# Attention with mixed adapters on one core: query and key parts copied on chip into the score stacks, with a rebuilt start

**Trace summary.** One profiled execution on the slowest core, in us unless ns is written; L12 is line 12 of the kernel. 1 busy time (PEld: TensorE's weight loads), 2 busy tenths in 40 slices (PEclk: granted clock), 3 DMA queues, 4 the chain that ended last, 5 costly groups with the idle time before them and its releaser, 6 DMA issues.

```text
span 178.2 us, 3769 instructions
## 1 busy us (share of the span) xinstructions
PE 149.3 (84%) x1245; PEld 92.9 (52%) x1246; DVE 129.0 (72%) x320; ACT 115.8 (65%) x281; POOL 111.6 (63%) x154
## 2 busy tenths in 40 slices
PE   5839726398888959999999999999999999998770
PEld 1515411196546546665766666666665656655220
DVE  2886868135887976887969797886989889895201
ACT  3135990007886728797977979797867757678640
POOL 7929992068794978979678696965743404134033
PEclk9996995559999969999999999999999999999998
DMA  2842599993768390678595958769496674010100
GB/s 61 226 169 62 150 267 206 232 251 97 177 178 179 73 213 14 120 181 181 136 185 156 233 107 199 142 159 199 117 221 156 117 149 91 4 31 4 33 29 29
DMA packets 28709, 24.64 MB, mean 138 GB/s; under 512 B 3530, under 2 KB 25298, under 8 KB 28690
## 3 DMA queue, kind: packets, MB, share of 16 engines
q1 hardware_dynamic: 28048, 24.39, 59.6%
q10 hardware_dynamic: 610, 0.01, 0.2%
q0 software_dynamic: 32, 0.00, 0.0%
HBM read 15.87 MB, written 8.39 MB: 136 GB/s over the span
## 4 chain that ended last, share of the span: by engine, by line
POOL 34%; issue 30%; DMA 12%; DVE 7%; PE 6%; SPq 5%; ACT 4%; POOLq 1%; ACTq 0%; DVEq 0%
POOL z L316 6%; POOL result L344 6%; POOL summed L353 6%; POOL normed L336 5%; POOL rest L327 5%; DMA parts_dram<-parts 4%; DMA stack<-parts_dram 3%; DMA ids_col<-in_L_ffn_ids_dram 3%; POOL parts L329 3%; DVE nmax L649 2%; PE out_ps L776 2%; SPq L235 2%; PE qk_ps L851 2%; SPq L194 2%; DVE bn L558 2%
## 5 line engine op out<-in xcount | busy, mean ns | idle before, releaser
L649 DVE TENSOR_REDUCE nmax<-max_ps 128x2 f32<-128x512 f32 x128 | 82.2, 674 | 20.3 <-PE max_ps L789 20.0
L454 ACT ACTIVATE probs<-exp_ps 128x512 f32<-128x512 f32 x128 | 72.8, 593 | 24.4 <-PE exp_ps L805 23.7
L789 PE MATMUL max_ps<-stack 96*128 96x256 bf16 x256 | 51.2, 283 | 14.0 <-DMA stack<-parts_dram 7.3
L805 PE MATMUL exp_ps<-stack 98*128 98x256 bf16 x256 | 48.9, 274 | 1.9 <-ACT probs L454 1.7
L789 PEld LDWEIGHTS max_ps<-stack 96*128 96x128 bf16 x256 | 19.4, 98 | 40.5 <-DVE nmax L649 13.9
L336 POOL TENSOR_TENSOR normed<-att,rden 128x256 f32<-128x256 f32 x16 | 9.9, 620 | 44.2 <-DVE rden L684 44.2
L820 PE MATMUL out_ps<-probs,values 128*32 128x256 f32 x512 | 34.3, 385 | 0.7 <-ACT probs L454 0.7
L805 PEld LDWEIGHTS exp_ps<-stack 98*128 98x128 bf16 x256 | 24.1, 98 | 9.2 <-ACT probs L454 5.5
L316 POOL TENSOR_SCALAR z<-x_flat,mean_var,rstd 128x128 f32<-128x128 f32 x28 | 22.8, 820 | 9.2 <-DVE rstd L580 9.1
L677 DVE STREAM_TRANSPOSE att<-out_ps 128x512 f32<-128x512 f32 x16 | 11.5, 717 | 16.1 <-PE out_ps L820 16.1
L820 PEld LDWEIGHTS out_ps<-probs,values 128*32 128x32 f32 x512 | 13.4, 109 | 13.0 <-issue 3.8
(11 more groups left out here) (93 smaller groups left out, 145.2 us busy)
## 6 DMA issues: line engine op xcount, KB each, us to landing
parts_dram<-parts SPq DMA_DIRECT2D x16, 384.0 KB, 4.9
stack<-parts_dram SPq DMA_DIRECT2D x15, 384.0 KB, 4.6
stack<-parts_dram SPq DMA_DIRECT2D x15, 256.0 KB, 5.2
stack<-parts_dram SPq DMA_DIRECT2D x17, 128.0 KB, 5.5
out_dram<-result SPq DMA_DIRECT2D x16, 128.0 KB, 4.9
x_flat<-in_L_attn_x_dram SPq DMA_DIRECT2D x1, 768.0 KB, 7.8
x_flat<-in_L_attn_x_dram SPq DMA_DIRECT2D x1, 640.0 KB, 8.0
x_flat<-in_L_attn_x_dram SPq DMA_DIRECT2D x2, 256.0 KB, 3.2
```

The source lines that it names most:

```text
L454: nc.scalar.activation(probs[:, u, :, :], exp_ps[u % 2][:, :, :], ACT.Exp, scale=SCALE)\
L649: nc.vector.tensor_reduce(nmax[:, n % 2, u * TT:(u + 1) * TT], max_ps[u % 2][:, :, :], AX.X, ALU.max, negate=True).then_inc(max_done, 1)
L789: last = nc.tensor.matmul(max_ps[u % 2][:, t, :], stack[0:STACK, s, 0, u, t * P:(t + 1) * P], stack[0:STACK, s, 1, u, :], start=True, stop ...
L805: last = nc.tensor.matmul(exp_ps[u % 2][:, t, :], stack[:, s, 1, u, t * P:(t + 1) * P], stack[:, s, 0, u, :], start=True, stop=True)
```

**Timings so far.**

| | before |
|---|---|
| time, median of 3 runs | 177.47 us (177.01 to 179.58) |
| the profiled execution's own time | 180.02 us |
| span of the profile | 178.2 us |
| PE busy | 149.3 us (84%) |
| VectorE busy | 129.0 us (72%) |
| ScalarE busy | 115.8 us (65%) |
| GpSimd busy | 111.6 us (63%) |
| DMA queue of SyncE | 28048 packets, 24.39 MB, 59.6% of 16 engines |

**Computes.**

```python
x = L0_attn_x                                       # (16, 256, 128)
xn = _layernorm(x)
# _L0_attn_ref(xn, Wq, bq, Wk, bk, Wv, bv, gamma, beta), H = 8, dk = 16:
xn2 = (xn - mean) * rsqrt(var + 1e-5) * gamma + beta
q, k = (xn2 @ Wq + bq), (xn2 @ Wk + bk)             # to (B, H, S, 16)
v = xn2 @ Wv + bv                                   # to (B, H, S, 128)
p = softmax(q k^T / sqrt(16))
att = (p v).reshape(S, B, D, H).sum(-1).reshape(B, S, D)
# _L0_ffn_ref(xn, W, b, ids, weights):
ffn = sum_k weights[k] * (xn @ W[ids[k]]^T + b[ids[k]])
out = x + att + ffn
```

**Change tried.** The parts no longer go through DRAM. Each of the six parts of a batch is copied by its own DMAs, twelve of 64 KB per batch, straight from the tile of parts to the places in the stack that use it, most on SyncE's queue and half of the first batch's on ScalarE's. The first batch is split by VectorE straight from PSUM, the second by GpSimd. The start-up phase is put into another order on every engine: tokens come in five groups instead of four, adapters are loaded from two queues, z of batches 3 and 4 is made by ScalarE, the weights' scaling moves to ScalarE, the mixing diagonals to one GpSimd instruction, the sum of the value weights to VectorE. Queries and keys run 4 batches ahead in the loop instead of 6. The loop begins with 10 heads of scores done and grows that lead to 14; statistics of 20 token tiles lie in the loop (12 before), and the Newton iteration for roots runs twice in it (once before).

```diff
 P = 128
 EPS = 1e-5
-LEAD_PROJ, LEAD_VALUES = 6, 1
-LEAD_SCORES = 14
-STACKS, SCRATCHES, TOKENS, VALUES, PARTS = 5, 8, 9, 6, 4
-EARLY_Z, EARLY_SPLIT, EARLY_QK = 2, 2, 4
+LEAD_PROJ, LEAD_VALUES = 4, 1
+FIRST_SCORES, LEAD_SCORES = 10, 14
+STACKS, TOKENS, VALUES, PARTS = 5, 7, 6, 4
+EARLY_Z, MIDDLE_Z, EARLY_SPLIT, EARLY_QK = 2, (3, 4), 1, 4
...
+    PAIRS = [(0, 3), (1, 4), (2, 5), (1, 3), (2, 4), (2, 3)]
+    COPIES = 2 * len(PAIRS)
...
+        def copied(engine, n):
+            if n >= 0:
+                engine.wait_ge(stack_loaded[n % STACKS], 16 * COPIES * (n // STACKS + 1))
+        def copy_parts(engine, n, part):
+            side = 0 if part < 3 else 1
+            for group, pair in enumerate(PAIRS):
+                if pair[side] == part:
+                    engine.dma_start(stack[DK * group:DK * (group + 1), n % STACKS, side, :, :].rearrange("k h s -> k (h s)"),
+                                     parts[:, n % PARTS, part, :]).then_inc(stack_loaded[n % STACKS], 16)
...
+        def group_of(n):
+            return max(g for g, (lo, hi) in enumerate(STATS) if lo <= n * TT)
+        def scores_before(t):
+            return min(B * H, t + 1 + LEAD_SCORES, FIRST_SCORES + 5 * (t + 1) // 4)
+        def ahead(t):
+            return range(scores_before(t - 1) if t else FIRST_SCORES, scores_before(t)) if t < B * H else range(0)
+        def last_scored(t):
+            return [n for n in range(1, B) if H * n + H - 1 in ahead(t)] if 0 <= t < B * H else []
...
-            def write_parts(n):
-                if n >= B:
-                    return
-                if n >= SCRATCHES:
-                    m = n - SCRATCHES
-                    sp.wait_ge(stack_loaded[m % STACKS], 16 * LOADS * (m // STACKS + 1))
-                split_done(sp, n, 3)
-                sp.dma_start(scratch[n % SCRATCHES].rearrange("r (p s) -> p r s", p=P), parts[:, n % PARTS, :, :])\
-                  .then_inc(parts_stored[n % PARTS], 16)
-            def read_stack(n):
-                if n >= B:
-                    return
+            def copy(n, *which):
+                if n < B:
+                    release(sp, exp_scores, (n - STACKS + 1) * H)
+                    for part in which:
+                        if part in (2, 3):
+                            sp.wait_ge(qk_in_sbuf, 2 * n + part - 1)
+                        else:
+                            split_done(sp, n, 2 if part in (1, 4) else 3)
+                        copy_parts(sp, n, part)
...
                     sp.dma_start(out_tiles[:, n * TT:(n + 1) * TT, :], result[:, n % 2, :, :])\
                       .then_inc(stored[n % 2], 16)
+            load_tokens(0)
+            sp.dma_start(wq_sb[:, :], Wq).then_inc(qk_loaded, 16)
+            sp.dma_start(wk_sb[:, :], Wk).then_inc(qk_loaded, 16)
+            load_tokens(1)
+            for side, bias in enumerate((bq, bk)):
+                sp.dma_start(bqk_col[:, side:side + 1], bias.rearrange("(p a) -> p a", a=1)).then_inc(bias_loaded, 16)
+            load_tokens(2)
             sp.dma_start(wv_sb[:, :], Wv).then_inc(wv_loaded, 16)
             load_adapters(sp, 0, 6)
...
+            copy(0, 2, 1, 0)
+            copy(1, 2, 3)
+            copy(1, 1, 4, 0, 5)
+            sp.wait_ge(ones_set, 1)
+            sp.dma_start(stack[STACK:ROWS, :, 1, :, :].rearrange("r s h n -> r s (h n)"), ones_bf[:, :])\
+              .then_inc(ones_rows, 16)
+            copy(2, 2, 3, 1, 4, 0, 5)
             write_rows(0)
...
+            load_tokens(3)
+            copy(3, 2, 3)
+            load_tokens(4)
+            copy(3, 1, 4, 0, 5)
             for i in range(0, B + 1):
...
+                copy(i + LEAD_PROJ, 2, 3)
+                if i + 1 < B:
+                    write_rows(i + 1)
+                copy(i + LEAD_PROJ, 1, 4, 0, 5)
                 store(i - 1)
...
             for q in stored:
                 sp.wait_ge(q, 16 * B // 2)
...
+            pool.indirect_dma_start(bsel[:, :], None, b, bass.IndirectOffsetOnAxis(ap=ids_col[:, 0:1], axis=0))\
+                .then_inc(abias_loaded, 16)
+            pool.wait_ge(z_early, TT * EARLY_Z)
+            normalize(2)
+            split(1)
+            value_biases()
             split(2)
             split(3)
             normalize(5)
...
             output_bias()
...
             for i in range(0, B + 1):
+                split(i + LEAD_PROJ)
                 divide(i - 1)
...
                 add_tokens(i)
...
+                if i in (0, 3):
+                    reciprocal_roots(ROOT_GROUPS + i // 3)
                 normalize(i + LEAD_PROJ + 2)
         @block.scalar
...
                     last.then_inc(values_ready, 1)
             roots(0)
...
+            weights_in_order()
+            act.dma_start(mix_col[:, :], weights.rearrange("(k a) -> k a", a=1)).then_inc(mix_loaded, 16)
+            load_adapters(act, 6, 7)
             tokens(0)
...
+            load_adapters(act, 7, K)
+            roots(1)
             queries_keys(0, 0)
             queries_keys(0, 1)
...
+            act.wait_ge(qk_in_sbuf, 2)
+            copy_parts(act, 0, 3)
             tokens(1)
...
+            split_done(act, 0, 2)
+            copy_parts(act, 0, 4)
+            split_done(act, 0, 3)
+            copy_parts(act, 0, 5)
             queries_keys(1, 0)
             queries_keys(1, 1)
...
+            act.dma_start(bv_sb[:, :], bv.rearrange("(n j) -> n j", j=H)).then_inc(bv_loaded, 16)
+            tokens(2)
+            roots(2)
             queries_keys(2, 0)
             queries_keys(2, 1)
+            negated_means(2)
+            normalize(3)
+            normalize(4)
+            nc.scalar.activation(warm[:, 1:2], ones[:, 0:1], ACT.Exp)
+            tokens(3)
             tokens(4)
...
             queries_keys(3, 0)
             queries_keys(3, 1)
...
             maxima(0)
             mixed()
...
             for i in range(0, B + 1):
...
+                for u in range(H):
+                    exponential(i, u)
+                    if u == 5:
+                        tokens(i + LEAD_PROJ + 1)
+                    for n in last_scored(i * H + u - 1):
+                        maxima(n)
+                    if (i, u) == (0, 1):
+                        value_columns(0)
+                        mixed_biases()
+                    if u == (3 if i else 5):
+                        value_columns(i + LEAD_VALUES)
+                    if u < 2:
+                        queries_keys(i + LEAD_PROJ, u)
...
             def split(n):
...
+                low, middle, high = parts[:, n, 0:6:5, :], parts[:, n, 1:5:3, :], parts[:, n, 2:4, :]
+                dve.wait_ge(qk_in_sbuf, 2 * n + 2)
+                for side in range(2):
+                    nc.vector.scalar_tensor_tensor(rest_ps[:, side, :], qk_bank(n)[:, side, :], bias_qk[:, side:side + 1],
+                                                   parts[:, n, 2 + side, :], ALU.add, ALU.subtract).then_inc(split_early, 1)
+                dve.wait_ge(split_early, 4 * n + 2)
+                nc.vector.tensor_copy(middle, rest_ps[:, :, :]).then_inc(split_early, 1)
+                dve.wait_ge(split_early, 4 * n + 3)
+                nc.vector.tensor_tensor(low, rest_ps[:, :, :], middle, ALU.subtract).then_inc(split_early, 1)
...
             nc.vector.memset(ones[:, :], 1.0).then_inc(ones_ready, 1)
             dve.wait_ge(x_loaded[0], 16)
...
+            tile_statistics(*STATS[0])
             variances(0)
             deviations(0)
             normalize(0)
+            dve.wait_ge(bias_loaded, 48)
             bias_in_order_of_heads()
...
             dve.wait_ge(x_loaded[1], 16)
...
+            tile_statistics(*STATS[1])
+            variances(1)
             biases()
...
             deviations(1)
             normalize(1)
             split(0)
...
+            dve.wait_ge(x_loaded[2], 16)
+            tile_statistics(*STATS[2])
             variances(2)
...
+            deviations(2)
+            ratios()
+            for m in range(H):
+                maximum(m)
             value_weights()
...
             maxima_low(0)
...
+            for m in range(H, FIRST_SCORES):
+                maximum(m)
             for i in range(0, B + 1):
...
+                for u in range(H):
+                    for m in ahead(i * H + u):
+                        maximum(m)
+                    for n in last_scored(i * H + u - 2):
+                        maxima_low(n)
+                    if u == 1:
+                        attended(i - 1)
+                        denominators(i - 1)
+                    if (i, u) == (0, 4):
+                        mixture(0)
+                    if u == (4 if i else 6):
+                        mixture(i + LEAD_VALUES)
+                    if (i, u) == (0, 2):
+                        dve.wait_ge(x_loaded[3], 16)
+                        tile_statistics(STATS[3][0], STATS[3][0] + 4)
+                    if (i, u) == (0, 5):
+                        tile_statistics(STATS[3][0] + 4, STATS[3][1])
```

(196 more changed lines are left out.)

293 lines of the change are left out of this document (66 added, 227 removed).

**Outcome.** Run time went up by 12.8%.

The changed kernel takes 203.06 us (median of 4 runs, 199.83 to 203.84) where the kernel before takes 178.45 us beside it: a ratio of 1.128, 95% interval 1.117 to 1.139. The ratio, unlike the median, leaves out runs more than 1.5% above a kernel's fastest, which for the changed kernel leaves 199.83 and 202.41 us. By it the kernel is slower by some 23 us.

What follows compares the result with a forecast made beforehand. The prediction took the loop's start and PE's 8 us per iteration to set the end: 177.5 - 14 (earlier start) + 4 (work moved into the loop) = 167.5 us. It predicted 167 us, range 160 to 177.

Steps and rivals of the forecast that it cites:

- steady iterations stay at PE's 8 us: In the loop: a steady iteration keeps PE's 8 us, as PE's work in it is unchanged; no time added or saved.
- The rival: On-chip copies in the loop: packets nearer 90 ns, iterations about 10 us, kernel near 187; slower by over 2% had chance 0.09.
- The start: Before the loop: without the DRAM trip, first scores at about 17 us and loop start near 31, 14 us earlier.
- What the loop takes over: First iterations: two projections, eight tiles of statistics, four maxima and a second Newton chain move in, charged 4 us in all.

**Why the prediction was wrong.**

**The main cause.** The changed kernel is some 23 us slower, most of it because SyncE can't issue DMAs (start them, one by one) fast enough. A batch takes twelve copies, two rows of maxima and a store: fifteen issues, one every 0.64 us, 9.6 us at least, where PE needs 8. The iteration became about 10 us while copies lasted: batches 4 to 12 took 80.6 us instead of 61.4, and of them batches 4 to 10 took 60.7 instead of 46.6. Making only six copies a batch, with start, leads and order unchanged, brought batches 4 to 10 to 47.9 us; making twelve copies of half the size, with the same packets and bytes as those six, left them at 61.2 and the kernel at 203.9 us. So the number of issues is the cause in these batches, and not packets, bytes or the landing of copies. Some 3 us more were lost ahead of batch 4, and even with six copies a batch the kernel took 185.06 us at the fastest, above the forecast's range of 160 to 177 and above the kernel before.

**The step that failed: steady iterations stay at PE's 8 us.** The prediction kept the loop at PE's pace because PE's work is unchanged. PE's work did allow 8 us: with six copies a batch an iteration took 8.00. But the prediction added up SyncE's issues for the start only, and for that it took 0.43 us each, the price of an issue that loads a stack from DRAM in the start of the old kernel. In the loop of the changed kernel a group of six copies fills 3.80 us, 0.63 each, and one is issued every 0.64. The queue was never summed over an iteration: fifteen at 0.43 would still have fitted into 8 us, fifteen at 0.64 do not. In the kernel before, seven issues of 0.38 to 0.51 us left SyncE idle more than half the time.

**The rival had the right place and the wrong mechanism.** The prediction's way to a slower kernel was the copies' packets: 1536 of 512 B per batch, which at 90 ns each instead of 61 would make an iteration 10 us and the kernel 187. Measured, a packet takes 0.396 x 200.6 x 16 / 37932 = 33.5 ns, and the DMA engines are busy 0.36 of an iteration. That an iteration did take some 10 us, as that case had it, is luck: it came by the issues. The Trainium skill, "DMA: Bandwidth & Descriptors", section "Issuing engines are not separate DMA queues", says that the sequencer's time to initiate a DMA is "usually small relative to the DMA itself". Here that holds for one copy, 0.64 us against 2.7 us to landing, but not for the queue: landings overlap and issues on one queue don't. No run spread the loop's copies over a second engine's queue.

**The start: 14 us were forecast, and no gain is shown.** First scores were expected near 17 us and the loop near 31; they came at 21.5 and 36.0, against 24.7 and 45.2 before. SyncE's first 18 copies there took 12.82 us, one every 0.64 and 1.3 of waiting. And the loop's first shifted score was the wrong mark. The new loop begins with 10 heads scored instead of 14 and with the first values, their biases and eight tiles of statistics still to do, so that its first iteration takes 35.96 to 51.61 us, 15.7, where it took 45.22 to 54.26 before, 9.0. The first finished batch (its transpose on VectorE) is 2.6 us earlier, at 54.4 instead of 57.0, but four other executions with this start, in kernels whose loops differ, came to it at 56.3 to 60.5 us. In part that is a column of biases, issued behind the second group of tokens in this start, which took 2.9 us to land in the profiled execution of the changed kernel, 4.9 to 6.6 in those four, and 2.4 in the kernel before.

**What the loop takes over: 4 us were charged, 5.7 came.** Batches 0 to 4 take 41.4 us instead of 35.7, so start and loop together, forecast to gain 10 us, lost 3 by batch 4. PE waited 2.8 us in them (0.88 and 1.88) for rows of maxima, so issues have a part in it. With half as many copies these batches took 40.9 us, but there the granted clock fell to 0.78 and 0.87 in two of the iterations, where it stayed at 1.00 in the changed kernel. In that run two iterations of 9.0 us have VectorE at 7.7 where statistics lie in them, and in one of 11.3 us PE waits 1.7 us for the normalized tokens that GpSimd makes behind the second Newton chain. No run took these out one by one; how the 5.7 us divide stays open.

**What other runs showed.** With the rows of maxima issued ahead of all copies the kernel took 204.3 us: order alone doesn't help a queue without free time. The old kernel with eight small DMAs more in an iteration, of 4 KB each, took 188.2 us in one run instead of 179.4, so issues alone cost time even where no copy is made. With two copies joined in one DMA, and eleven issues in an iteration, it took 210.9 us: these copies kept the DMA engines busy 67.7% of the span instead of 39.6%, and a row of maxima that PE waited for took 5.55 us to land instead of 1.7. With the loop put back to the trip through DRAM it took 197.7 us although SyncE had issues to spare: PE waited 15.0 us in all for late stacks. The shorter lead of projections, 4 batches, probably fits only a short trip, but no run had the old lead of 6 beside the new start.

**What to carry to other kernels.**

Treat the queue that issues DMAs as an engine: sum its issues over one iteration, at a price read from issues of the same kind in a queue as full, and compare that with the pace of the slowest engine. Replacing one large transfer by many small ones can free the DMA engines and still lose, and the profile shows it as idle engines, a low DMA share, and issues without a gap. Measure a faster start by when the same piece of work is finished, not by when a loop whose content was changed begins.

**What the runs showed of the hardware that I had not expected.**

- An issue's price did not grow with the size of the transfer. A copy from SBUF to SBUF took 0.65 us with 32 KB, 0.63 with 64 KB and 0.66 with 128 KB (groups of six, six and five: 3.90, 3.80 and 3.31 us), a write of 384 KB of parts to DRAM 0.38 us. It did depend on what was issued just before: the same 128 KB store took 0.42 us behind loads from DRAM in the kernel before and 0.59 behind copies in the changed one. What sets the price was not settled.
- Copies that fill two interleaved halves of the stack, 128 KB in one DMA, took 5.3 us to land where those of 64 KB took 2.7, and they raised the DMA engines' busy share from 39.6% to 67.7% at equal bytes. What makes them slow was not settled.
